# The inverse norms of q move from a product over the rows into the softmax's exponential

### What is the reference?

```python
def l2norm(t):
    return t / jnp.clip(jnp.linalg.norm(t, axis=-1, keepdims=True), 1e-12)
...
q = l2norm(q) * qs
k = l2norm(k) * ksc
q, k = rotary_xpos(q, k)
o = local_attention(q, k, v)      # windows of 128, each sees itself and the one before
...
sim = jnp.einsum('bhwid,bhwjd->bhwij', bq, bk)      # bq = 8 q
sim = jnp.where(mask, -jnp.finfo(sim.dtype).max, sim)
attn = jax.nn.softmax(sim, axis=-1)
out = jnp.einsum('bhwij,bhwjd->bhwid', attn, bv)
```

### What was edited?

The q rows are left without their norms. The row extreme of the masked scores is now a maximum; VectorE multiplies it by -1 and by the q row's inverse norm, two numbers a row for each head and beat, and ScalarE's exponential takes that as bias and the inverse norm as scale. GpSimd multiplies only the k rows; TensorE transposes a q tile as soon as its rotation is added.

```diff
@@ -1255,7 +1255,7 @@
     vv = [sb(f"vv{t}", [P, INNER]) for t in range(NQ)]
     qkT = [sb(f"qkT{w}", [P, HC, C2]) for w in range(2)]
     pr = [[sb(f"pr{g}_{q}", [P, SC]) for q in range(3)] for g in range(2)]
-    mx = sb("mx", [P, BEATS, 2, 2]); rsum = sb("rsum", [P, BEATS, 2, 2]); rinv = sb("rinv", [P, BEATS, 2, 2])
+    mx = sb("mx", [P, BEATS, 2, 2]); eb = sb("exp_bias", [P, BEATS, 2, 2]); rsum = sb("rsum", [P, BEATS, 2, 2]); rinv = sb("rinv", [P, BEATS, 2, 2])
     on = sb("on", [P, NQ, INNER])
     gg = [on[:, q, :] for q in range(2)]
@@ -1293,6 +1293,7 @@
     tab_ready, b1_sum, b1_ready = sem("tab_ready"), sem("b1_sum"), sem("b1_ready")
     hs_ready, qkv_done, sq_ready, rot_ready = mem["hs_ready"], sem("qkv_done"), sem("sq_ready"), sem("rot_ready")
     ss_ready, nrm_ready, rn_ready = sem("ss_ready"), sem("nrm_ready"), sem("rn_ready")
+    bias_scaled = sem("bias_scaled")
     added, normed, v_ready = sem("added"), sem("normed"), sem("v_ready")
     qk_turned, qkT_ready = sem("qk_turned"), sem("qkT_ready")
     s_done, pt_done, pt_out = ([sem(f"{n}_{g}") for g in "ab"] for n in ("s_done", "pt_done", "pt_out"))
@@ -1437,10 +1438,10 @@
                 t = qk[m // 2][m % 2]
                 nc.gpsimd.tensor_tensor(t, t, rs[m % 2][:, :], ALU.add).then_inc(added, 1)
             pool.wait_ge(rn_ready, n + 1)
-            for m in range(2 * NQ):
-                pool.wait_ge(added, 8 * n + m + 1)
-                t = qk[m // 2][m % 2]
-                nc.gpsimd.tensor_tensor(heads(t), heads(t), rn[:, m // 2, m % 2, :].unsqueeze(2).broadcast_to([P, HEADS, DH]), ALU.mult).then_inc(normed, 1)
+            for t0 in range(NQ):
+                pool.wait_ge(added, 8 * n + 2 * t0 + 2)
+                t = qk[t0][1]
+                nc.gpsimd.tensor_tensor(heads(t), heads(t), rn[:, t0, 1, :].unsqueeze(2).broadcast_to([P, HEADS, DH]), ALU.mult).then_inc(normed, 1)
             if ffn is not None and ffn[0] == DEPTH - 1:
                 add_x1(n, ffn[1])
             follows = n + 1 < DEPTH * NP_
@@ -1536,7 +1537,10 @@
             if m == 0:
                 pe.wait_ge(rot_ready, 8 * n + 8)
                 pe.wait_ge(v_ready, NQ * n + NQ)
-            pe.wait_ge(normed, 8 * n + m + 1)
+            if m % 2:
+                pe.wait_ge(normed, NQ * n + m // 2 + 1)
+            else:
+                pe.wait_ge(added, 8 * n + m + 1)
             if m >= 4:
                 pe.wait_ge(qkT_ready, 8 * n + m - 3)
             for c in range(HC):
@@ -1720,7 +1724,7 @@
             act.wait_ge(nrm_ready, 2 * n + 1)
             S(nrm[:, :, :, :], nrm[:, :, :, :], ACT.Ln).then_inc(nrm_ready, 1)
             act.wait_ge(nrm_ready, 2 * n + 2)
-            wait(act, normed, 8 * n)
+            wait(act, normed, NQ * n)
             S(rn[:, :, :, :], nrm[:, :, :, :], ACT.Exp, scale=-0.5).then_inc(rn_ready, 1)
             if ffn is not None:
                 nc.scalar.preload_act_table_set("gelu_and_others")
@@ -1751,10 +1755,12 @@
                     next_hi(n)
                 if b < BEATS:
                     for g in range(2):
-                        act.wait_ge(sm_ready, UNITS * n + 2 * b + g + 1)
+                        act.wait_ge(bias_scaled, UNITS * n + 2 * b + g + 1)
                         t = pr[g][b % 3]
-                        S(t[:, 0:WIN], t[:, 0:WIN], ACT.Exp, scale=-1.0, bias=mx[:, b, g, 0:1], accum_out=rsum[:, b, g, 0:1])
-                        S(t[:, WIN:SC], t[:, WIN:SC], ACT.Exp, scale=-1.0, bias=mx[:, b, g, 1:2], accum_out=rsum[:, b, g, 1:2]).then_inc(probs_ready, 1)
+                        c, s = divmod(b, PAIR)
+                        r = [rn[:, WINS * s + w, 0, 2 * c + g:2 * c + g + 1] for w in range(WINS)]
+                        S(t[:, 0:WIN], t[:, 0:WIN], ACT.Exp, scale=r[0], bias=eb[:, b, g, 0:1], accum_out=rsum[:, b, g, 0:1])
+                        S(t[:, WIN:SC], t[:, WIN:SC], ACT.Exp, scale=r[1], bias=eb[:, b, g, 1:2], accum_out=rsum[:, b, g, 1:2]).then_inc(probs_ready, 1)
             result_hi(n, 3)
         act.wait_ge(cst_ready, 2)
@@ -1816,9 +1822,14 @@
             wait(dve, pt_done[g], BEATS * n + b - 2)
             for w, (i, j) in enumerate(((0, WIN), (WIN, SC))):
-                last = V.tensor_tensor_reduce(out=pr[g][b % 3][:, i:j], in0=bank[S_BANKS[g]][:, i:j], in1=mask[:, i:j], scale=-1.0, scalar=3e38,
-                                              op0=ALU.add, op1=ALU.min, accum_out=mx[:, b, g, w:w + 1])
+                last = V.tensor_tensor_reduce(out=pr[g][b % 3][:, i:j], in0=bank[S_BANKS[g]][:, i:j], in1=mask[:, i:j], scale=1.0, scalar=-3e38,
+                                              op0=ALU.add, op1=ALU.max, accum_out=mx[:, b, g, w:w + 1])
             last.then_inc(sm_ready, 1)
+
+        def exp_bias(n, b, g):
+            c, s = divmod(b, PAIR)
+            dve.wait_ge(sm_ready, UNITS * n + 2 * b + g + 1)
+            V.scalar_tensor_tensor(eb[:, b, g, :], mx[:, b, g, :], -1.0, rn[:, WINS * s:WINS * (s + 1), 0, 2 * c + g], ALU.mult, ALU.mult).then_inc(bias_scaled, 1)
         def inverses(n, b):
             dve.wait_ge(probs_ready, UNITS * n + 2 * b + 2)
@@ -1909,7 +1920,9 @@
                 if 1 <= b <= BEATS:
                     inverses(n, b - 1)
                 if b < BEATS:
+                    exp_bias(n, b, 0)
                     mask_scores(n, b, 1)
+                    exp_bias(n, b, 1)
                 if 1 <= b <= BEATS:
                     scale_probs(n, b - 1)
                 if 2 <= b < BEATS + 2:
```

### What did one profiled run look like?

How to read it: one execution, slowest core, us unless ns; L and a number is a source line. 1 busy time by engine, 2 the same in 40 slices (tenths; PEclk the granted TensorE clock), 3 DMA queues, 4 the chain that set the end, 5 groups by cost and what they waited for, 6 DMA issues and landing times.

```text
span 2368.4 us, 56047 instructions
## 1 busy us (share of the span) xinstructions
PE 2115.3 (89%) x22090; PEld 1383.7 (58%) x22090; DVE 1779.3 (75%) x5457; ACT 1090.0 (46%) x3158; POOL 649.4 (27%) x531
## 2 busy tenths in 40 slices
PE   6888888884899999679879999999999999999996
PEld 5777777773788888533345444555454454444552
DVE  5555555556877787579769988889988889888894
ACT  2333333331232223135456655666556566555561
POOL 0000000002333331254233443234442334433340
PEclk9999999999999999799899999999999999999998
DMA  3000000011333333343100000000000000000000
GB/s 150 12 10 12 12 10 12 12 46 34 65 95 102 106 97 88 89 119 98 35 1 1 15 10 13 13 13 1 1 6 1 19 15 19 14 11 19 19 15 18
DMA packets 64036, 84.35 MB, mean 36 GB/s; under 512 B 14564, under 2 KB 52024, under 8 KB 63784
## 3 DMA queue, kind: packets, MB, share of 16 engines
q1 hardware_dynamic: 57256, 63.65, 8.9%
q0 software_dynamic: 6528, 17.25, 2.6%
HBM read 59.38 MB, written 21.50 MB: 34 GB/s over the span
## 4 chain that ended last, share of the span: by engine, by line
PE 37%; DVE 8%; ACT 3%; issue 2%; POOL 1%; DVEq 0%; POOLq 0%
PE bank L1514 10%; PE bank L1487 9%; PE bank L1588 4%; PE bank L1530 4%; PE bank L1564 2%; DVE pr L1819 2%; PE bank L1577 2%; DVE pr L1832 2%; PE bank L1557 1%; PE bank L1543 1%; PE bank L1555 1%; ACT qkT L1730 1%; DVE pr L1831 1%; DVE pT L1837 1%; POOL xn_raw L1423 1%
## 5 line engine op out<-in xcount | busy, mean ns | idle before, releaser
L718 ACT ACTIVATE gelu<-p_h,b 128x360 f32<-128x360 f32 x192 | 107.8, 562 | 271.0 <-PE p_h L653 253.7
L1438 POOL TENSOR_TENSOR qk_rows<-qk_rows,rs 128x512 f32<-128x512 f32 x128 | 162.0, 1271 | 132.6 <-DVE rs L1790 130.5
L1819 DVE CUSTOM_DVE_ANT_0 pr<-bank,mask 128x128 f32<-128x128 f32 (+1 forms) x512 | 158.2, 348 | 49.3 <-PE bank L1557 48.1
L241 ACT ACTIVATE t_f<-p_f 128x32 f32<-128x32 f32 x256 | 50.6, 198 | 267.7 <-PE p_f L169 267.7
L1443 POOL TENSOR_TENSOR qk_rows<-qk_rows,rn 128x512 f32<-128x512 f32 x128 | 162.9, 1306 | 24.0 <-ACT rn L1724 24.0
L804 POOL DMA_INDIRECT rin<-h_rows,tok x72 | 110.2, 1530 | 207.1 <-PE p_t L639 169.3
L506 POOL TENSOR_TENSOR in_sub<-in_sub,slot_consts 128x1152 f16<-128x1152 f16 (+1 forms) x2 | 8.1, 4064 | 558.4 <-DVE in_sub L498 558.4
L304 DVE SCALAR_TENSOR_TENSOR keep<-t_f,cell 128x32 f32<-128x32 f32 x256 | 49.4, 193 | 148.0 <-ACT t_f L241 148.0
L1419 POOL TENSOR_TENSOR xn_raw<-x 128x512 f32<-128x512 f32 x16 | 20.3, 1270 | 510.9 <-DVE x L1859 510.9
L669 PE MATMUL p_y<-w_hi,hid_hi 128*120 128x256 f16 x576 | 157.0, 273 | 0.0
L669 PE MATMUL p_y<-w_hi,hid_lo 128*120 128x256 f16 x576 | 157.0, 273 | 0.0
(11 more groups left out here) (327 smaller groups left out, 6951.4 us busy)
## 6 DMA issues: line engine op xcount, KB each, us to landing
w_raw<-in_L_ffn_W SPq DMA_DIRECT2D x16, 1024.0 KB, 9.6
expert_rows<-yout SPq DMA_DIRECT2D x24, 360.0 KB, 3.2
xt<-in_xT_tb SPq DMA_DIRECT2D x4, 1024.0 KB, 10.3
h_rows<-rows SPq DMA_DIRECT2D x32, 128.0 KB, 1.7
xr<-in_x_rows SPq DMA_DIRECT2D x8, 512.0 KB, 5.9
x_kept<-x SPq DMA_DIRECT2D x16, 256.0 KB, 2.9
x_chunk<-x_kept SPq DMA_DIRECT2D x16, 256.0 KB, 2.8
out_features<-x SPq DMA_DIRECT2D x16, 256.0 KB, 2.1
```

The lines of the kernel that those rows point to most:

```text
L718: nc.scalar.activation(gelu[u % 3][:, :], p_h[u % 3][:, :], ACT.Gelu, bias=b1[c // CPE][:, j:j + 1], scale=1.0 / E_SCALE).then_inc(gelu_re ...
L1438: nc.gpsimd.tensor_tensor(t, t, rs[m % 2][:, :], ALU.add).then_inc(added, 1)
L1819: last = V.tensor_tensor_reduce(out=pr[g][b % 3][:, i:j], in0=bank[S_BANKS[g]][:, i:j], in1=mask[:, i:j], scale=-1.0, scalar=3e38, op0=ALU ...
```

### How fast was the old version?

| what | value |
|---|---|
| measured time, median of 3 | 2368.82 us |
| profiled execution | 2370.16 us, span 2368.4 us |
| TensorE (PE) busy | 2115.3 us, 89% of the span |
| VectorE (DVE) busy | 1779.3 us, 75% |
| ScalarE (ACT) busy | 1090.0 us, 46% |
| GpSimd (POOL) busy | 649.4 us, 27% |
| products with inverse norms, L1443 | 128 times, 162.9 us busy, mean 1306 ns, 1190.0 to 2282.3 us |
| from one turn's first product to the next, first layer | 1402.52 to 1474.05 us: 71.5 us |
| one turn, second layer, 1809.00 to 1882.40 us | 73.4 us; PE busy 69.37, DVE 63.27, ACT 43.01, POOL 29.07 |
| of it, beats 5 to 7, 1863.00 to 1871.50 us | 8.5 us; PE busy 7.22, DVE 8.50, ACT 6.63 |
| first turn: eight products | from 1190.04 us, 8.04 us; first scores at 1199.48 us |

### Did it help?

The kernel now needs 0.77% more time.

The changed kernel takes 2386.16 us (median of 4 runs, 2385.01 to 2386.84); the kernel before took 2368.13 us (4 runs) beside it. The ratio is 1.0077, 95% interval 1.0063 to 1.0091: 18 us slower.

The account below looks back on a forecast made before the run. In the sixteen attention turns TensorE was taken to set the end nearly everywhere, VectorE in softmax beats 2, 5, 6 and 7. Terms: 22 - 13 - 4 = 5 us slower, forecast 2374 us, range 2361 to 2387.

Parts of the forecast that it names:

- GpSimd's saved products by themselves give nothing where TensorE has its up projections; only the first turn gains: Attention turns: four of eight GpSimd multiplications removed, 1.29 us each; only the first turn's transposes wait, gaining about 4 us.
- GpSimd gets to its later work 5 us earlier, and that work stops slowing VectorE's scalings in the second layer: Second-layer turns: halves 5.2 us earlier, off the first probability scalings; seven turns gain 1.9 us each, 13 us.
- The price of the added operations a beat: Softmax beats: two tiny VectorE operations cost 0.12 and 0.21 us, 0.33 us a beat.
- The number of beats that pay it: Softmax: four critical beats (2, 5, 6, 7) make 1.3 us a turn, first turn all eight, 2.6 us; sum 22 us.
- ScalarE is held by its own queue, so the exponentials' later start costs little: Softmax: exponentials start later by the added operations, but ScalarE is mostly held by its own queue; no separate cost summed.

Follow-up runs that it names:

- the GpSimd part alone: Changed kernel without bias operations, exponential and mask sign as in the kernel before, q's norms left out of the computation: 2354.87 us, ratio 0.9938 to the kernel before.

### Why the direction was right and the sum too small

The kernel got 18 us slower (2368.13 to 2386.16 us), where 5 us slower was forecast, with a chance of 0.45 for slower. The time lies inside the forecast range, 2361 to 2387 us, by less than 1 us. Of the terms below one was too large and one too small, and one cost was left out. The main cause of the 18 us is two operations of 2 numbers a row that VectorE makes in each of the eight softmax beats of an attention turn (a beat handles two heads of one sequence) to form the exponential's bias. Added to a kernel that otherwise has only the GpSimd part of the change, and with nobody reading their result, they took the time from 2354.87 to 2383.20 us: 28.3 us. Each beat's VectorE work grew by 0.34 us, and of eight beats only two, 3 and 4, hide it wholly.

- **GpSimd's saved products by themselves give nothing where TensorE has its up projections; only the first turn gains.** Right. Forecast about 4 us, measured 3.4 us (69.44 to 66.03 us for the first turn with the GpSimd part alone).
- **GpSimd gets to its later work 5 us earlier, and that work stops slowing VectorE's scalings in the second layer.** The mechanism was right, the size too large: 13 us forecast, 10.5 us measured. The forecast took one turn of 73.4 us for seven like it. In the trace before, the first of the seven adds no x1 on GpSimd and took 71.53 us already; only the other six, 73.3 us on average, had anything to lose, 1.75 us each. With four useless products put behind the useful ones on GpSimd the time went back from 2354.87 to 2364.48 us, and VectorE's scalings beside GpSimd's work took up to 1.20 us again instead of 0.28 and 0.35. So the gain lies in when GpSimd works, not in which products TensorE waits for. With the GpSimd part alone the kernel is 14.0 us faster than before.
- **The price of the added operations a beat.** Right: estimated 0.33 us, measured 0.34 (0.14 for the one that stands behind the reciprocal, 0.20 for the one right behind the accumulator's read that it waits for).
- **The number of beats that pay it.** This step failed. The forecast took four, beats 2, 5, 6 and 7, that is 1.3 us a turn, and 22 us in all. The trace of the kernel with unread biases shows 1.76 us in a first-layer turn: those four pay about 0.35 us each, but beats 0 and 1, which the forecast had free, pay another 0.39 us together. Beats 3 and 4 are free, as forecast. The first turn, for which eight paying beats and 2.6 us were forecast, pays 1.7 us (66.03 to 67.75 us). The term was 22 us and measured 28.3.
- **ScalarE is held by its own queue, so the exponentials' later start costs little.** The part on the later start was right: with the exponentials waiting for the biases, and a fixed number as scale, the kernel took 2384.32 us, against 2383.20 us with biases that nobody waits for, which is within the spread of the runs. But the step failed in what it left out: the exponential itself gets longer when its scale is a column instead of a number, by 93 ns, and the forecast put that at nothing. In the kernel with the GpSimd part alone, such a column costs 12.3 us (2354.87 to 2367.18 us), as VectorE's reciprocals then wait for ScalarE. On top of the biases it costs only 2 to 3 us (2384.32 to 2386.16 us; 2.7 us in the traces of fifteen turns). The waits fit this: from 1260 us on the reciprocals wait for exponentials 30 times with the column alone, 16.2 us, and 15 times with column and biases, 9.1 us, once a turn. The reading is that beats already lengthened by 0.34 us give ScalarE most of its added 0.37 us a beat.

In sum: 14.0 us gained, 31.3 us paid (2386.16 - 2354.87), where 17 and 22 were forecast. Of the 12 us between forecast and result, 6 come from the paying beats, 3 from the column and 3 from the gain; all three erred to the same side, and that the range held them by less than 1 us is luck. The difference of medians across the groups of runs, 17.3 us, fits the 18 us measured side by side.

### What carries over to other kernels?

In this kernel, moving a product over whole tiles into an instruction that "has a scale anyway" traded work of an idle engine for small operations on the engine that sets the pace; count such new operations by what they add from start to start on that engine, and in every repetition where it is not clearly waiting. A saving on an engine off the path can still pay, by what its later work no longer meets: here the GpSimd part alone was 14 us. Two added costs on two engines of one loop need not add up: 28.3 us and 12.3 us alone were 31.3 us together.

### What did the runs show of the hardware that was not expected?

- An exponential whose scale is a column takes 589 ns for 256 columns and 485 for 128, against 496 and 393 with a number: 92 to 93 ns more at either size.
- VectorE's scaling of 128x256 float32 values takes 0.34 us alone and up to 1.27 us beside GpSimd's cast and subtraction, while its masks, which read PSUM, take the same 0.42 us (128x256) beside them.
- The profiled run of the kernel with biases and a fixed number as scale had a granted clock of 0.50 (1.2 GHz) from 60 to 590 us, the gated recurrence, where the kernel before had 1.00 (2.4 GHz). TensorE was busy 434.24 us of the 530 there, against 434.48. Its matmuls of 16 and 64 columns took 174 and 242 ns each at either level by the records; why is open. Nor was the time longer for it: of the four runs of one kernel, the one with a mean clock of 0.86 took 2354.71 us and those with 0.98 took 2353.91 to 2355.32. First the kernel with the fixed scale, then the kernel before:

```profile
60.00:590.00 530.00, 434.24 (x10858) 391.11 (x10855) 292.82 (x1651) 185.84 (x983) 15.86 (x13) 0.50 0.06 18
60.00:590.00 530.00, 434.48 (x10860) 391.18 (x10857) 294.27 (x1654) 187.01 (x983) 16.17 (x13) 1.00 0.06 18
```

(Stretch, its length, busy time and instructions of PE, PEld, DVE, ACT and POOL, granted clock, DMA share, GB/s.)
